# Attention and FP8 feed-forward on one core: normalisation in five uneven groups, turned pair by pair

**Profiler page.** The page is one execution under the profiler, slowest core; times in us unless marked ns, Lnnn a source line. Parts: engine busy times, 40 slices in busy tenths (PEclk is TensorE's granted clock), DMA queues, the critical chain, the costliest instruction groups (busy, mean ns, idle before and its releaser), DMA issues.

```text
span 495.5 us, 15342 instructions
## 1 busy us (share of the span) xinstructions
PE 426.6 (86%) x5004; PEld 177.7 (36%) x5004; DVE 417.2 (84%) x689; ACT 367.7 (74%) x814; POOL 308.5 (62%) x386
## 2 busy tenths in 40 slices
PE   0453889999999999999999999999999999989994
PEld 0333332334343434343333333333434343434332
DVE  4999797888889888988898988998898989889611
ACT  2555427878888878888888878888787888878881
POOL 4375473677776766677667666766776777722233
PEclk9865556999999999999999999999999999999997
DMA  8435024142414241515142332424142424130010
GB/s 239 132 105 171 2 86 119 65 131 69 131 61 142 70 146 54 159 54 156 57 135 78 116 97 90 123 75 131 62 137 75 139 77 139 56 110 23 25 44 21
DMA packets 82539, 48.34 MB, mean 98 GB/s; under 512 B 4163, under 2 KB 80326, under 8 KB 82502
## 3 DMA queue, kind: packets, MB, share of 16 engines
q1 hardware_dynamic: 74182, 43.67, 28.9%
q10 hardware_dynamic: 8320, 4.19, 3.0%
HBM read 26.09 MB, written 17.30 MB: 88 GB/s over the span
## 4 chain that ended last, share of the span: by engine, by line
PE 48%; DVE 13%; issue 12%; ACT 11%; DMA 5%; POOL 5%; SPq 3%; ACTq 1%; DVEq 0%; POOLq 0%
PE ps_values L1043 15%; PE ps_cols L1012 13%; ACT probs L623 9%; PE ps_side L1062 6%; PE ps_side L1068 4%; PE ps_side L1103 3%; DMA k_stack<-scratch_k 3%; PE ps_side L1080 3%; DMA xg<-in_L_attn_x 2%; DVE maxima L859 2%; DVE stats L710 2%; DVE heads L875 2%; PE ps_side L1097 1%; DVE inverse L869 1%; DVE largest L763 1%
## 5 line engine op out<-in xcount | busy, mean ns | idle before, releaser
L859 DVE TENSOR_REDUCE maxima<-ps_rows 128x4 f16<-128x1024 f32 x256 | 311.7, 1227 | 33.6 <-PE ps_rows L989 30.4
L623 ACT ACTIVATE probs<-ps_cols 128x512 f32<-128x512 f32 x512 | 278.4, 600 | 51.2 <-PE ps_cols L1012 49.3
L1043 PE MATMUL ps_values<-probs,v_pad 128*32 128x256 f32 x2048 | 164.7, 393 | 4.5 <-ACT valuesT L666 1.3
L1012 PE MATMUL ps_cols<-q_stack,k_stack 32*128 32x256 f16 x1024 | 138.8, 275 | 16.9 <-ACT probs L623 6.8
L989 PE MATMUL ps_rows<-k_stack,q_stack 32*128 32x256 f16 x1024 | 138.7, 282 | 2.9 <-ACT xnT L594 2.0
L507 POOL TENSOR_SCALAR x_magic<-x_magic 128x256 f32<-128x256 f32 x32 | 13.0, 407 | 110.8 <-DVE x_magic L909 70.0
L1012 PEld LDWEIGHTS ps_cols<-q_stack,k_stack 32*128 32x128 f16 x1024 | 42.6, 92 | 108.0 <-ACT probs L623 64.6
L1043 PEld LDWEIGHTS ps_values<-probs,v_pad 128*32 128x32 f32 x2048 | 41.3, 108 | 60.7 <-issue 60.0
L470 POOL TENSOR_TENSOR turned<-turned,table 128x512 f32<-128x512 f32 x32 | 40.7, 1273 | 9.1 <-ACT turned L637 8.9
L637 ACT ACTIVATE turned<-ps_side,bias_cols 128x256 f32<-128x256 f32 x64 | 30.4, 474 | 20.7 <-PE ps_side L1062 19.6
L989 PEld LDWEIGHTS ps_rows<-k_stack,q_stack 32*128 32x128 f16 x1024 | 41.5, 93 | 8.8 <-issue 3.4
(11 more groups left out here) (99 smaller groups left out, 461.9 us busy)
## 6 DMA issues: line engine op xcount, KB each, us to landing
q_stack<-scratch_q SPq DMA_DIRECT2D x32, 256.0 KB, 3.5
k_stack<-scratch_k SPq DMA_DIRECT2D x32, 256.0 KB, 3.8
xg<-in_L_attn_x ACTq DMA_DIRECT2D x8, 512.0 KB, 5.4
xc<-xnT SPq DMA_DIRECT2D x16, 256.0 KB, 2.4
scratch_q<-parts SPq DMA_DIRECT2D x16, 256.0 KB, 2.5
scratch_k<-parts SPq DMA_DIRECT2D x16, 256.0 KB, 2.5
x_rows<-in_L_attn_x SPq DMA_DIRECT2D x32, 128.0 KB, 2.1
out<-result SPq DMA_DIRECT2D x32, 128.0 KB, 2.0
```

The source lines that it names most:

```text
L623: nc.scalar.activation(probs[:, h % 8, :], ps_cols[:, h % 2, :], ACT.Exp, scale=SCALE)\
L859: v.tensor_reduce(to, ps_rows[u % 2][:], AX.X, ALU.max, negate=True).then_inc(rows_reduced, 1)
L1012: ins = mm(ps_cols[:, j, kt * SEQ:(kt + 1) * SEQ], k_stack[rows, buf, t, kt * P:(kt + 1) * P], q_stack[rows, buf, t, :], start=True, stop= ...
L1043: ins = mm(ps_values[32 * j:32 * j + 32, g * SEQ:(g + 1) * SEQ], v_pad[:, buf, kt, h, :], probs[:, h % 8, kt * SEQ:(kt + 1) * SEQ], start= ...
```

**Timings so far.**

| What | Value |
|---|---|
| median of three runs | 497.95 us (496.14 to 499.22) |
| the profiled execution | 497.53 us, span 495.5 us |
| TensorE matmul | 426.6 us busy, 86% |
| VectorE | 417.2 us busy, 84% |
| ScalarE | 367.7 us busy, 74% |
| GpSimd | 308.5 us busy, 62% |
| granted TensorE clock, mean | 0.935 |

**Computes.**

```python
def _layernorm(x, axis=-1, eps=1e-05):
    m = jnp.mean(x, axis=axis, keepdims=True)
    v = jnp.var(x, axis=axis, keepdims=True)
    return (x - m) / jnp.sqrt(v + eps)
...
q = _rope(x @ Wq.T + bq)
k = _rope(x @ Wk.T + bk)
v = x @ Wv.T + bv
...
scores = jnp.einsum('bhqd,bhkd->bhqk', q, k) * scale
attn = jax.nn.softmax(scores, axis=-1)
vals = jnp.einsum('bhqk,bhkd->bhqd', attn, v)
...
return vals @ Wo.T + bo
...
def quant_fp8(x):
    amax = jnp.max(jnp.abs(x)).astype(jnp.float32)
    scale = jnp.minimum(FP8_MAX / jnp.maximum(amax, 1e-12), FP8_MAX)
    x_fp8 = jnp.clip(x * scale, -FP8_MAX, FP8_MAX).astype(jnp.float8_e4m3fn)
    return (x_fp8, 1.0 / scale)
w_fp8, w_scale = quant_fp8(weight)
x_fp8, x_scale = quant_fp8(x2d)
acc = jnp.matmul(x_fp8.astype(jnp.float32), w_fp8.astype(jnp.float32).T)
out2d = (acc * (x_scale * w_scale) + bias).astype(jnp.bfloat16)
...
xn = _layernorm(x, axis=-1)
x = x + _L0_attn_ref(xn, ...) + _L0_ffn_ref(xn, ...)
```

**Change tried.** The statistics are taken in groups of 4, 12, 16, 16 and 16 tiles, x stays on chip in one tile of 64 x 128 columns (and is read from there for the residual, so its second load goes), and pairs of batches are normalised into a ring of four and turned one by one: pairs 4 to 15 between the row maxima of batches 0 and 1. VectorE normalises only two tiles of pair 0, the rest is shared by GpSimd and ScalarE. The searches for the largest magnitude read `xnT`, four in batch -1 and four in batch 0; the steps of the weight's quantisation go to batches -1 and 0. The quantisation of a batch's x moves one batch later. Batch pair 0 is projected from `xnT` directly, and the setup loads have semaphores of their own. GpSimd normalises pairs 1 to 15 between the cuts of batches 0 and 2.

```diff
-GROUP = 8
-GROUPS = TILES // GROUP
-GROUP_BUFS = 4
-
-DVE_TILES, ACT_TILES = 2, 3
+PAIRS = BATCH // 2
+STATS_OF = [slice(0, 4), slice(4, 16), slice(16, 32), slice(32, 48), slice(48, 64)]
+RING = 4
...
-NORM_GROUPS = {(-4, 1): 2, (-4, 3): 3, (-4, 5): 4, (-4, 6): 5, (-4, 7): 6, (-3, 0): 7}
-TURN_GROUPS = {(-4, 1): 1, (-4, 3): 2, (-4, 5): 3, (-4, 6): 4, (-4, 7): 5, (-3, 0): 6, (-2, 4): 7}
-LARGEST_OF_GROUPS = {(-4, 1): 1, (-4, 3): 2, (-4, 5): 3, (-4, 6): 4, (-4, 7): 5, (-3, 0): 6, (-2, 6): 7}
+TURNS = {(-3, 1): 1, (-3, 3): 2, (-3, 5): 3, (-2, 3): 4, (-2, 4): 5, (-2, 5): 6, (-2, 6): 7, (-2, 7): 8, (-1, 0): 9,
+         (-1, 1): 10, (-1, 2): 11, (-1, 3): 12, (-1, 4): 13, (-1, 5): 14, (-1, 6): 15}
+LARGEST_OF = {(-1, 4): 0, (-1, 5): 1, (-1, 6): 2, (-1, 7): 3, (0, 1): 4, (0, 3): 5, (0, 5): 6, (0, 7): 7}
+WEIGHT_STEPS = {(-1, 0): 0, (-1, 1): 1, (-1, 2): 2, (-1, 3): 3, (-1, 4): 4, (-1, 5): 5, (-1, 6): 6, (-1, 7): 7,
+                (0, 0): 8, (0, 1): 9}
+SCALE_STEPS = {(1, 2): (0, 1), (1, 3): (2, 3), (1, 4): (4,)}
 
 
 FIRST_JOBS = {(-4, 2): ("q0", 0), (-4, 3): ("q1", 0), (-4, 4): ("k0", 0), (-4, 5): ("k1", 0),
               (-4, 7): ("largest_w", 0), (-2, 4): ("q0", 2), (-2, 5): ("q1", 2), (-2, 6): ("k0", 2),
-              (-2, 7): ("k1", 2), (-1, 0): ("v0", 0), (-1, 1): ("largest_x", 0), (-1, 2): ("v1", 0),
-              (-1, 4): ("turn_maxima", 0), (-1, 5): ("q0", 4), (-1, 6): ("q1", 4), (-1, 7): ("weight8", 0)}
+              (-2, 7): ("k1", 2), (-1, 0): ("v0", 0), (-1, 2): ("v1", 0),
+              (-1, 4): ("turn_maxima", 0), (-1, 5): ("q0", 4), (-1, 6): ("q1", 4), (0, 2): ("weight8", 0),
+              (1, 1): ("largest_x", 0)}
...
-        xg = sbuf("xg", [P, GROUP_BUFS, GROUP, P], F32)
-        xn = sbuf("xn", [P, 2, GROUP, P], F32)
...
+        xg = sbuf("xg", [P, TILES, P], F32)
+        xn = sbuf("xn", [P, RING, 4, P], F32)
...
+        def tiles_of(j):
+
+            if j == 0:
+                return {"dve": (0, 1), "pool": (2,), "act": (3,)}
+            if j < 4:
+                return {"dve": (), "pool": (0, 1), "act": (2, 3)}
+            return {"dve": (), "pool": (0, 1, 2), "act": (3,)}
+
+        def stats_of(j):
+
+            return min(4, (j + 4) // 4) if j else 0
...
             def body(it):
+                if lead_in(it):
+                    for c in range(2):
+                        store_parts(c, it, 4)
+                    load_stacks(it, 4)
+                    load_stacks(it, 5)
+                    load_xc(it, 6)
+                    load_xc(it, 8)
+                    store_parts(0, it, 6)
+                    return
...
+            def normalise(j):
+
+                pool.wait_ge(rstd_ready, stats_of(j) + 1)
+
+                if due(count := j - RING + 1):
+                    pool.wait_ge(pair_turned, count)
+                for i in tiles_of(j)["pool"]:
+                    t = 4 * j + i
+                    ins = g.tensor_scalar(xn[:, j % RING, i, :], xg[:, t, :], minus_mean[:, t:t + 1], rstd[:, t:t + 1],
+                                          ALU.add, ALU.mult)
+                ins.then_inc(pool_normalised, 1)
...
-                    g.tensor_tensor(x_bias[:], x_rows[:, k % 2], bias, ALU.add).then_inc(x_bias_ready, 1)
+                    rows = xg[:, bass.ds(batch(it, k) * 2, 2), :]
+                    g.tensor_tensor(x_bias[:], rows, bias, ALU.add).then_inc(x_bias_ready, 1)
...
 
             def body(it):
                 for k in range(UNROLL):
+                    cut(k % 2, it, k + 4 - k % 2)
                     if lead_in(it) and k == 1:
-                        normalise(4)
-                    if lead_in(it) and k == 2:
-                        for group in (5, 6, 7):
-                            normalise(group)
-                    cut(k % 2, it, k + 4 - k % 2)
+                        for j in range(1, PAIRS):
+                            normalise(j)
                     finish(it, k - 2)
                     add_bias(it, k - 1)
-                    quantise(it, k)
+                    quantise(it, k - 1)
 
             rounds(pool, body)
+            quantise(ROUNDS, -1)
             finish(ROUNDS, -2)
...
+            def copy_pair(j):
+                act.wait_ge(pair_turned, j + 1)
+                nc.scalar.copy(xnT[:, j * 2 * SEQ:(j + 1) * 2 * SEQ], ps_cols[:, j % 2, :]).then_inc(pair_copied, 1)
+
+            for group, tiles in enumerate(STATS_OF):
+                act.dma_start(xg[:, tiles, :], x_tiles[tiles].rearrange("t p d -> p t d"))\
+                   .then_inc(rows_loaded[group], 16)
...
+                    if lead_in(it) and (k, s) == (0, 3):
+                        take_root(1)
+                    if lead_in(it) and (k, s) == (0, 5):
+                        take_root(2)
+                        for j in (1, 2, 3):
+                            normalise(j)
+                        act.wait_ge(wo_turned, 1)
+                        nc.scalar.copy(woT[:], ps_values[:, 0:P]).then_inc(weights_ready, 1)
+                        take_root(3)
+                        normalise(4)
+                        take_root(4)
+                    if j := first_at(TURNS, it, k, s):
+                        copy_pair(j)
+                        if j + RING < PAIRS:
+                            normalise(j + RING)
...
+            def take_stats(group):
+                dve.wait_ge(rows_loaded[group], 16)
+                for i in range(STATS_OF[group].start, STATS_OF[group].stop):
+                    v.bn_stats(stats[:, i, :], xg[:, i, :]).then_inc(stats_ready, 1)
+
+            def take_variance(group):
+
+
+                tiles = STATS_OF[group]
+                dve.wait_ge(stats_ready, tiles.stop)
+                for i in range(tiles.start, tiles.stop):
+                    ins = v.bn_aggr(moments[:, i, :], stats[:, i, :])
                 step(ins)
-                v.tensor_scalar(minus_mean[:, r, :], moments[:, r, :, 0], -1.0, None, ALU.mult)
-                v.tensor_scalar(spread[:, r, :], moments[:, r, :, 1], EPS, None, ALU.add).then_inc(variance_ready, 1)
-                fill_in(0, 1, 2, 3)
+                v.tensor_scalar(spread[:, tiles], moments[:, tiles, 1], EPS, None, ALU.add).then_inc(variance_ready, 1)
+                v.tensor_scalar(minus_mean[:, tiles], moments[:, tiles, 0], -1.0, None, ALU.mult)\
+                 .then_inc(mean_ready, 1)
+
+            def take_rstd(group):
+                tiles = STATS_OF[group]
+                part = newton[:, 0:tiles.stop - tiles.start]
                 dve.wait_ge(root_ready, group + 1)
...
-                for i in range(DVE_TILES):
-                    ins = v.tensor_scalar(xn[:, r, i, :], xg[:, group % GROUP_BUFS, i, :], moments[:, r, i, 0:1],
-                                          rstd[:, r, i:i + 1], ALU.subtract, ALU.mult)
-                ins.then_inc(normalised, 1)
-
-            def group_max(group):
-                dve.wait_ge(normalised, group + 1)
-                dve.wait_ge(pool_normalised, group + 1)
-                dve.wait_ge(act_normalised, group + 1)
-                v.tensor_reduce(largest[:, group:group + 1], xn[:, group % 2].rearrange("p a b -> p (a b)"), AX.X,
-                                ALU.max, apply_absolute_value=True).then_inc(group_largest, 1)
-
-
...
+                step(v.reciprocal(rstd[:, tiles], root[:, tiles]))
+                step(v.tensor_tensor(part, rstd[:, tiles], rstd[:, tiles], ALU.mult))
+                step(v.tensor_tensor(part, part, spread[:, tiles], ALU.mult))
+                step(v.tensor_scalar(part, part, -0.5, 1.5, ALU.mult, ALU.add))
+                dve.wait_ge(mean_ready, group + 1)
+                v.tensor_tensor(rstd[:, tiles], rstd[:, tiles], part, ALU.mult).then_inc(rstd_ready, 1)
+
+            def part_max(i):
+                dve.wait_ge(pair_copied, 2 * i + 2)
+                v.tensor_reduce(largest[:, i:i + 1], xnT[:, i * 4 * SEQ:(i + 1) * 4 * SEQ], AX.X, ALU.max,
+                                apply_absolute_value=True).then_inc(part_largest, 1)
...
+            take_stats(0)
+            take_variance(0)
             dve.wait_ge(biases_turned, 1)
-            v.tensor_copy(bias_cols[:], ps_side[:, 0:9].rearrange("p (a b) -> p a b", a=3))\
+            v.tensor_copy(bias_cols[:], ps_values[:, P:P + 9].rearrange("p (a b) -> p a b", a=3))\
              .then_inc(bias_cols_ready, 1)
+            take_rstd(0)
+            dve.wait_ge(rstd_ready, 1)
+            for i in tiles_of(0)["dve"]:
+                ins = v.tensor_scalar(xn[:, 0, i, :], xg[:, i, :], minus_mean[:, i:i + 1], rstd[:, i:i + 1],
+                                      ALU.add, ALU.mult)
+            ins.then_inc(normalised, 1)
+            take_stats(1)
+            take_variance(1)
+            dve.wait_ge(rest_loaded, 64)
+            reorder(wo_order[:], raw[:, 3, :]).then_inc(wo_reordered, 1)
+            take_rstd(1)
+            take_stats(2)
+            take_variance(2)
```

(141 more changed lines are left out.)

156 lines of the change are left out of this document (45 added, 111 removed).

**Predicted.** VectorE was taken to set the order in the first 74 us, TensorE and VectorE locked together behind. The sum 497.95 - 4 (earlier exponentials) + 2.5 (searches) + 1.5 (tail) - 3 (clock) gave 495 us; predicted 494.5, range 487 to 502 us.

**Effect.** The edit cost 2.0% of the run time.

The changed kernel takes 508.15 us (median of four runs, 503.71 to 509.65), the kernel before 497.04 us beside it: a ratio of 1.0205, 95% interval 1.0129 to 1.0282. The change made the kernel slower. The profiled execution is the longest of the four, 509.65 us, span 508.0 us. Ratios compare executions in the faster of two states; the one profile of a slower execution, of the kernel without four searches (510.31 us), is read only up to 106 us, since TensorE's clock fell in it once more behind 475 us.

What follows compares the result with a forecast made beforehand.

Steps and rivals of the forecast that it cites:

- The start of the row maxima: Lead-in on VectorE: row maxima could begin near 37 us, where the first had come at 52.14 us.
- The work taken from VectorE ahead of its first row maximum: Lead-in on VectorE: seven searches leave, 8.5 us, and sixteen tiles of normalisation, 4 us.
- the smaller first load: Start of the lead-in: a smaller first load of x gives back about 2 us.
- The slots with a turn between the row maxima: TensorE at half clock between row maxima: turn, scores and mostly a projection, about 2.2 us per slot instead of 1.6.
- the exponentials: Batch 0, behind GpSimd's two cuts of 6 us from 54 us: first exponentials near 70 us instead of 74.36.
- The searches for the largest magnitude: Batch 0 on VectorE: four searches there make it need 16 us instead of 13.2, adding 2.5 us.
- The earlier rise of TensorE's clock: TensorE, working more densely from 37 us: its clock rises earlier, which may save 3 us.
- The tail: End of the kernel: the last batch's quantisation stands behind its heads, adding 1.5 us.
- The rival named for "slower": Interleaved stretch: 3 us slots at half clock, GpSimd's cuts 6 us later, end at 503.5 us; slower by over 1%: 0.14.

**Why the prediction was wrong.**

The main cause: VectorE, whose order sets the time up to the output of the first batch (its heads, the normalised values), stood idle for 16.4 us more up to there (33.0 us of 110.3 instead of 16.6 of 97.1), while its own work up to there fell by only 3.1 us. Half of the added idle time lies ahead of its first row maximum, where it waits for turned biases and a root; the other half lies behind it, where pairs are transposed ("turned") between the row maxima, and the first exponentials wait for GpSimd to cut batch 2 into its float16 parts. Everything behind the first batch's output ran 3.1 us faster than before and the tail 2.4 us slower, so the span of the profiled executions grew by 12.5 us, 495.5 to 508.0; the time grew by 2.05% (1.3 to 2.8%), some 10 us.

- **The start of the row maxima, forecast at 37 us, measured at 48.6.** This step failed first, and it makes 11.6 of the 15.5 us by which the span missed the forecast (12.5 us longer instead of 3 shorter). The work taken from VectorE ahead of its first row maximum was sized rightly (12.5 us forecast, 11.6 measured), and the smaller first load let the statistics begin 2.1 us earlier, as forecast. But both were subtracted from the old start as if VectorE would go on without waiting. It waits 9.4 us between 5.9 and 15.6 us: first for the biases, which TensorE turns behind weights that land at 10.9 us, then for the first root, which ScalarE takes at 15.3 us, behind the issue of the whole of x and behind its copies of those weights. In the kernel before, the turned biases came later still, at 14.2 us, and cost VectorE 0.6 us, because it had statistics to take ahead of them; here their copy stands ahead of the statistics of the next twelve tiles, which had landed by about 7.4 us (an estimate: issued by 1.7 us, 5.7 us to landing). To put those statistics first was not tried. With the last two x loads deferred and the root taken first, the wait for the biases stayed (5.8 us); the row maxima started 2.9 us earlier, the first batch's heads came 3.5 us earlier, and the time, 1.79% above the kernel before instead of 2.05%, did not change beyond its noise.
- **The slots with a turn between the row maxima, forecast at 2.2 us, measured at 2.64 us** up to 61 us, and shorter behind that, where a turn took about 0.6 us. The mechanism was right: TensorE at its lower clock, with turn, scores and projection one behind the other, and GpSimd, which cuts batch 2 only behind all its normalisations. These ended 17.8 us behind the first row maximum, where the forecast had 17; that longer and shorter slots cancelled is luck. From the first row maximum to the first exponential it took 33.7 us, where the forecast had 33 and the kernel before 22.2; so the 12 us by which the exponentials missed (82.3 instead of 70; before 74.4) are nearly all the late start, and the turns have cost the 11 us that they were given. With eleven pairs turned before the row maxima the exponentials came at 75.6 us and the kernel took 0.95% more than the kernel before instead of 2.05%.
- **The searches for the largest magnitude, forecast at 2.5 us; VectorE's work in the first batches grew by 8.4.** The sum compared batch 0's load on VectorE, 16 us, with a batch's usual length, 13.2, and took what it has over (2.8 us, put down as 2.5). But eight searches stand between the first row maximum and the first heads where one stood before. Four of them fall at 67 to 76 us, where the first exponentials wait for GpSimd's cuts anyway. The other four stand between the first exponential and the first heads, where VectorE is busy for 24.8 of 28.0 us (before 18.1 of 22.7) and has little slack to hide them in. With these four left out, and so the scale of x taken from half of x, the heads came 4.6 us earlier and the kernel took 1.19% more than the kernel before; TensorE's granted clock was higher there too, so not all of it need be VectorE's.
- **The earlier rise of TensorE's clock, forecast to save 3 us, a size that was worked out from no row, did not come.** A turn shortened from 1.05 to about 0.6 us near 62 us, but TensorE then waited 9 us for GpSimd's cuts, and its granted clock fell to 0.50. From first exponential to first heads it was 0.70, against 0.82 before. With transposes put into that wait the granted clock was higher afterwards (0.74 instead of 0.60 in 82 to 95 us), the way from first exponential to first heads took 25.5 us instead of 28.0, and no change of the time was resolved.
- **The tail, forecast at 1.5 us, measured at 2.1 us** from the last heads to the last output step: right in kind.
- **The rival named for "slower"** came nearest to the time, with 503.5 us, but by a step that weighs little here: slots of 3 us at the lower clock, and cuts 6 us late. The cuts were 12.4 us late (78.4 instead of 66), and 11.6 us of that are the late start, which the rival did not have.

What GpSimd's order costs by itself is not shown. With its tiles of eight pairs given to VectorE its cuts ended 12 us earlier, but VectorE, with 10 us more to do, was then busy for 56 of 57.6 us and the time stayed (ratio 1.021). With the turns ahead of the row maxima and the loads deferred, VectorE waited 3.7 us instead of 15.8 in the first batches, and the kernel came to 1.0057 (1.0023 to 1.0091) of the kernel before; those 3.7 us are from one of its shorter executions (498.9 us, median 501.3), and with the turns moved alone it was 8.8 us in one of the longer ones (505.4 us, median 503.3).

Added up for the two profiled executions, three things of similar size ate the 11.6 us that VectorE's lead-in had been relieved of and put the first heads 13.2 us later: 8.0 us more waiting in the lead-in, 8.4 us more waiting in the first batches, between turns and behind GpSimd's cuts, and 8.4 us of work, mostly searches, moved there. This is an account of where VectorE's time went; as effects on the time, the turns' is shown (about half of the loss), the searches' is shown less cleanly, and the lead-in's is not resolved. What makes the batches behind 3.1 us faster, the dropped load of x or the later quantisation, was not tried; nor is it known why runs of one kernel lie up to 6 us apart.

**What to carry to other kernels.**

When work is taken from the engine that sets the order, ask for each step that remains who feeds it and when: the first root, the first weight and the first load decide whether the freed time is a start or a wait. Work can also hide a wait: the same late biases cost VectorE 0.6 us in the kernel before, behind its statistics, and 6.2 us here, ahead of them. Work moved "among the first batches" is only free if the busiest engine waits there; measure busy and idle time of that engine between two events that both kernels have, rather than shares of the span. And read the times of several runs beside the positions of one: here two executions of one kernel can differ by more than some of the effects looked for.

**What the runs showed of the hardware.**

Issuing a DMA can hold the engine that issues it: the fourth and fifth x loads of 1,024 KB took 3.74 and 4.48 us of ScalarE's queue, the first two together 1.01 us. Deferred until pair 0 was copied, the last two took 0.71 and 1.22 us.

VectorE's small steps grew beside GpSimd's rotations: a product of 128 x 12 numbers took 1.19 us at 24.21 us, against 0.16 us for 128 x 4 at 15.98 us and 0.19 us for 128 x 16 at 40.93 us, where GpSimd was not rotating. The Trainium skill, page "GPSIMD Engine Reference", section "Key points", says that GpSimd shares its SBUF interfaces with VectorE and contends with VectorE instructions that have two SBUF inputs; this trace agrees.

A table load on ScalarE took 1.28 us, twice in the changed lead-in; the Trainium skill, page "ScalarE: Activation LUTs", section "What ACT_TABLE_LOAD costs", gives about 1,283 ns for it, and the trace agrees; of the drain of about 1,380 ns that the section adds for every switch, this trace shows nothing behind the two loads, where the next instruction starts 0.02 us later.
